# Values of three attentions in column strips of the PE array, and retention's scores in row strips

## The chip, the cores and the metric

The program runs on one core of a Trainium2 chip. The metric is the device time of one execution in microseconds; before the change the median of three runs is 8617.28 us (8598.88 to 8664.02). The core has a matrix engine (PE, with its weight loads shown as PEld), a vector engine (DVE), an activation engine (ACT), a general engine (POOL) and DMA queues started from SP and others. Matrix products land in eight PSUM banks of 128 partitions by 512 f32.

## The reference, cut to what matters

The model is a tower of four layers over 64 sequences of 128 tokens, width 128, 8 heads of 16. Each layer is an attention and an expert block, both added to h. The change touches three attentions: the hashed one of layer 1, retention in layer 2, and the relative one of layer 3. Their relevant products:

```python
# layer 1: per head and sequence, after the sort is undone as counts and masks
bo = jnp.einsum('bnij,bnje->bnie', probs, bv)
# layer 2, retention, q, k, v complex; decay mask g ** (n - m) for n >= m
scores = jnp.einsum('bhse,bhte->bhst', q, k) * _decay_mask(s)
y = jnp.einsum('bhst,bhte->bhse', scores, v).real
# layer 3
attn = jax.nn.softmax(logits, axis=3)
wv = jnp.einsum('bhij,bhdj->bhdi', attn, v)
wve = jnp.einsum('bhij,dij->bhdi', attn, rpe_v)
```

## The kernel before, in words

The program is a chain of phases. Each attention phase is a hardware loop of 16 iterations, one for a group of G = 4 sequences (N = 512 columns). In it every engine has its own instruction list; the order is written by hand, and engines wait for each other by semaphore counts. `Front` makes the layernorm of the next group (`f.dve`, `f.pool`, `f.pe`, `f.act`) in the middle of the present one.

**Layer 1** (`lsh_attend`). A unit is four (sequence, head) pairs; there are 8 units per iteration. On PE a unit is: window, filler products and counts for the next unit, turn (transposes of the probabilities, L1759), dots of the unit after the next (L1737), values (L1770: four products of a 128x128 weight, the turned probabilities `pT`, with 17 moving columns). After unit 7 come the turn of the next group's layernorm and its projections; ACT copies and squares them, DVE sums the squares, POOL takes the power, DVE scales the keys, and PE turns them at the top of the next iteration.

**Retention.** `project(i + 1)` writes q, k and two more products to banks 1 to 6. ACT copies k to `kT` (L2120) and q to `qm`, four times per tile, each copy scaled by `slot`, which keeps only the 32 rows of one of four head slots (L2123). A product of scores (L2073) has the full 128 rows of `kT` of one sequence as weights and 4 x 128 columns of `qm`: the zeros in `qm` separate the heads. There are four per sequence (two tiles by two parts), each into a bank of its own, and DVE multiplies each bank by the decay into `sT` (L2169). Values (L2081) are 16 products per sequence, weights 128x128 of `sT`, 16 moving columns of `vv`. PE's list runs scores(0), scores(1), values(0), scores(2), values(1), scores(3), turn, values(2), values(3), project. DVE's list makes the gate after its 4th product, and the next group's layernorm after its 8th. Then mean, centring, squares, POOL's power (L2028), scaling, PE's turn (L2097) and the output product.

**Relative attention.** PE's list: distances in 32x32 tiles (L2382), contents in 32-row strips (L2396), turns of the probabilities (L2408), values (L2424: 32 products per iteration, weights 128x128 of `probT`, 16 columns of `vt`), the next group's turn and projections (L2350), `wve` in 32-column strips (L2433), `o2` by 32x32 tiles (L2444), and the output norm.

An f32 product appears in the trace as two records, each with its weight load.

## Time and profile before

| | |
|---|---|
| median of three runs | 8617.28 us |
| lowest, highest | 8598.88, 8664.02 us |
| profiled execution | 8596.47 us, span 8594.6 us |
| PE, DVE, ACT, POOL busy | 5297.2, 4716.8, 2088.1, 1379.9 us |
| mean granted clock of PE | 0.683 of full |

The busy time of an engine is the sum over its instructions; it doesn't say which of it lies on the path. A stretch table adds for each stage the granted clock: 1.00 is 2.4 GHz, 0.50 is 1.2 GHz, and a value between them is a stretch with both. A timeline merges neighbouring records of one line into one row, with the idle time before it and what ended it in brackets.

### The profile page before, as it was taken

The numbers are of one execution on the slowest core, as the hardware profiler recorded it, in microseconds if no ns is written. First come the engines' busy times: TensorE is split into PE (matmuls) and PEld (weight loads), VectorE is DVE, ScalarE is ACT, GpSimd is POOL, SyncE is SP. The second block draws the span as 40 slices with busy tenths as digits, with TensorE's granted clock in tenths as the row PEclk, the third lists the DMA queues.
The fourth block names the chain that finished last, engine by engine and source line by source line (L and its number), as shares of the span: only waits on it lengthen the run. The fifth ranks groups of instructions, "written<-read, shape, count | busy, mean of one in ns | idle before, by whom it ended". The sixth has DMA issues, their size and how long they took to land. (4 is left out here: it accounts for less than half of the span.)

```text
span 8594.6 us, 107373 instructions
## 1 busy us (share of the span) xinstructions
PE 5297.2 (62%) x36392; PEld 4048.2 (47%) x36459; DVE 4716.8 (55%) x11971; ACT 2088.1 (24%) x4914; POOL 1379.9 (16%) x1403
## 2 busy tenths in 40 slices
PE   5777777768322220277777636888875656656585
PEld 3666666656211110145455435566564544445453
DVE  2556665562599999866666634344442333333545
ACT  1333333322000000033333212122123233332221
POOL 0000000016400000011111155111133000000155
PEclk9777777767655555577777668888867555555587
DMA  2000000005200000000000036000034111121144
GB/s 100 0 0 0 0 0 0 0 2 174 74 1 1 1 4 3 1 0 0 0 0 0 0 113 195 6 0 0 0 109 129 45 54 59 46 68 46 30 157 132
DMA packets 228098, 332.80 MB, mean 39 GB/s; under 512 B 33559, under 2 KB 145119, under 8 KB 226143
## 3 DMA queue, kind: packets, MB, share of 16 engines
q1 hardware_dynamic: 165727, 227.49, 8.7%
q0 software_dynamic: 28672, 58.78, 2.3%
q10 hardware_dynamic: 33408, 42.48, 1.4%
q8 instruction: 203, 3.33, 0.2%
q14 instruction: 88, 0.72, 0.0%
HBM read 197.00 MB, written 131.63 MB: 38 GB/s over the span
## 5 line engine op out<-in xcount | busy, mean ns | idle before, releaser
L509 POOL DMA_INDIRECT moe_ygot<-slot_y,moe_slot x448 | 427.3, 954 | 434.7 <-DMA slot_y<-moe_ybuf 231.3
L499 POOL DMA_INDIRECT slot_x<-moe_xn,moe_slot x448 | 433.6, 968 | 236.2 <-issue 135.2
L587 PE MATMUL bank<-moe_xT,moe_wbuf 128*128 128x256 f32 (+1 forms) x1296 | 442.2, 476 | 0.8 <-issue 0.6
L1081 PE MATMUL bank<-nys_yt,nys_um 128*128 128x128 f32 (+1 forms) x3072 | 394.9, 295 | 77.4 <-DVE nys_um L1291 77.4
L1081 PEld LDWEIGHTS bank<-nys_yt,nys_um 128*128 128x128 f32 x3072 | 389.9, 211 | 83.5 <-DVE nys_um L1291 83.5
L595 PEld LDWEIGHTS bank<-moe_wbuf,moe_hid 128*128 128x128 f32 x2960 | 366.4, 192 | 50.4 <-issue 43.1
L595 PE MATMUL bank<-moe_wbuf,moe_hid 128*128 128x128 f32 x2960 | 367.5, 275 | 0.0
L171 PE MATMUL bank<-const_ident 128*128 128x1 bf16 x353 | 65.0, 184 | 452.1 <-DVE lsk_hot L1511 247.4
L1291 DVE SCALAR_TENSOR_TENSOR nys_um<-nys_yt,nys_two 64x256 f32<-64x256 f32 x768 | 322.4, 420 | 38.2 <-ACT nys_yt L1162 17.1
L1878 DVE TENSOR_TENSOR lsa_hot<-lsa_ramp,lsa_places 128x512 bf16<-128x512 bf16 x520 | 325.0, 686 | 2.4
L833 DVE COPY moe_ybuf<-bank 128x256 f32<-128x256 f32 (+1 forms) x232 | 123.1, 531 | 364.1 <-PE bank L595 364.0
L2569 DVE TENSOR_TENSOR rel_prob<-bank,rel_e_in 128x256 f32<-128x256 f32 x256 | 90.7, 416 | 388.7 <-PE bank L2396 279.0
L171 PEld LDWEIGHTS bank<-const_ident 128*128 128x128 bf16 x353 | 38.1, 108 | 563.4 <-DVE lsk_hot L1511 270.4
L165 PE MATMUL bank<-const_ones,const_ident 128*128 128x512 bf16 x848 | 297.2, 479 | 8.1 <-issue 3.6
L587 PEld LDWEIGHTS bank<-moe_xT,moe_wbuf 128*128 128x128 f32 x1296 | 231.4, 193 | 103.7 <-issue 90.9
L2081 PEld LDWEIGHTS bank<-ret_vv,ret_sT 128*128 128x128 f32 x2048 | 267.6, 214 | 15.3 <-issue 15.3
L139 POOL TENSOR_TENSOR nysf_ln_rstd<-nysf_ln_veps,const_minus_half 128x4 f32<-128x4 f32 x17 | 17.2, 1010 | 1589.5 <-DVE nysf_ln_veps L128 1589.5
L2081 PE MATMUL bank<-ret_vv,ret_sT 128*128 128x16 f32 x2048 | 264.8, 278 | 0.0
L1591 PE MATMUL bank<-const_ident,lss_token 128*128 128x128 f32 x16 | 4.5, 438 | 396.0 <-DVE lss_token L1580 396.0
L1162 ACT ACTIVATE nys_yt<-bank 128x512 f32<-128x512 f32 x320 | 191.2, 598 | 221.5 <-PE bank L1081 221.5
L2482 ACT ACTIVATE rel_prob<-rel_prob,rel_peak 128x128 f32<-128x128 f32 x512 | 197.7, 387 | 189.4 <-DVE rel_peak L2573 189.4
L2547 DVE BATCH_NORM_STATS2 rel_stats<-bank 128x6 f32<-128x128 f32 x340 | 74.6, 285 | 301.2 <-PE bank L2350 300.8
(453 smaller groups left out, 12942.4 us busy)
## 6 DMA issues: line engine op xcount, KB each, us to landing
e_dram<-rel_e_out SPq DMA_DIRECT2D x64, 640.0 KB
rel_e_in<-e_dram SPq DMA_DIRECT2D x256, 128.0 KB
moe_wbuf<-in_moe_pack SPq DMA_DIRECT2D x94, 256.0 KB
moe_wbuf<-in_moe_pack SPq DMA_DIRECT2D x46, 514.0 KB
moe_xbuf<-slot_x SPq DMA_DIRECT2D x92, 256.0 KB
slot_y<-moe_ybuf ACTq DMA_DIRECT2D x92, 256.0 KB
moe_xbuf<-slot_x SPq DMA_DIRECT2D x140, 128.0 KB
slot_y<-moe_ybuf ACTq DMA_DIRECT2D x140, 128.0 KB
```

What stands on the lines that cost most here:

```text
L165: nc.tensor.matmul(s.ps[bank][:, :], s.ident16[:, :], bc(s.ones16[:, :].unsqueeze(1), [P, 4, P]), start=True, stop=True)
L499: nc.gpsimd.indirect_dma_start(out=s.xs[p][0:BLOCKS[p][1] * B, :], out_offset=bass.IndirectOffsetOnAxis(ap=slot[:, p, t:t + 1], axis=0), i ...
L509: nc.gpsimd.indirect_dma_start(out=ygot[:, n % Y_GOT, :], out_offset=None, in_=s.ys[p][0:BLOCKS[p][1] * B, :], in_offset=bass.IndirectOffs ...
L587: t.matmul(s.ps[LANES[k % len(LANES)]][:, 0:B], wbuf[:, g % W_BUFS, c * P:(c + 1) * P], xT[:, g % 2, 0:B], start=True, stop=True).then_inc ...
L595: mm = t.matmul(s.ps[5 + g % 2][:, c * P:(c + 1) * P], hid[:, g % 2, n, c * P:(c + 1) * P], wbuf[:, g % W_BUFS, AT2 + n * P:AT2 + (n + 1) ...
L833: v.tensor_copy(ybuf[:, g % Y_BUFS, :, :].rearrange("p c d -> p (c d)"), s.ps[5 + g % 2][:, 0:B]).then_inc(y_ready, 1)
L1081: mm = t.matmul(s.ps[1 + b][:, k * 2 * M:k * 2 * M + width * M], um[:, b * K + k, :, :].rearrange("p h m -> p (h m)"), yt[:, b * K + k, 0: ...
L1162: act(yt[:, pairs, :, :], product, ACT.Copy).then_inc(yt_ready, 1)
L1291: last = v.scalar_tensor_tensor(um[rows, b * K:(b + 1) * K, h, :], yt[rows, b * K:(b + 1) * K, 1, :], -1.0, bc(two[rows, :].unsqueeze(1), ...
L1878: c.done(v.tensor_tensor(hot[:, m, :, :].rearrange("p (o t) n -> p o t n", o=2), bc(ramp16[:, :].unsqueeze(1).unsqueeze(1), [P, 2, 2, P]), ...
L2081: mm = t.matmul(s.ps[2][:, at:at + DH], sT[:, b % 2, head // HALF, part, head % HALF, :], vv[:, b, head, part, :], start=part == 0, stop=p ...
L2482: last = act(prob[:, b % 2, k, :], prob[:, b % 2, k, :], ACT.Exp, bias=peak[:, b % 2, k:k + 1], accum_out=total[:, b, k:k + 1])
```

## The change

In the values of all three attentions the one 128-column weight is cut into four of 32 columns. Each strip of weights, 128 rows by 32 columns, is a product of its own at its own column position of the array, and writes its 32 partitions of the bank; moving data and sums are the same. The number of these products is four times as large.

In retention q is copied once (`qT`) and not masked. A product of scores takes 32 rows of `kT` and of `qT`, one head slot, with 128 moving columns, at that row position of the array. So 16 products of 128 columns replace four of 512. A bank now belongs to a row position and holds two tiles by two parts; scores go in two pairs of banks, and each pair waits until both of its banks were multiplied. DVE's product takes one bank as before, but its decay is read for two heads (one in each tile) and its result is spread over both tiles. `slot` and its making go.

```diff
--- before.py
+++ after.py
@@ -26,6 +26,7 @@
 HEADS = 8
 DH = P // HEADS
 VOCAB = 44
+STRIPS = [slice(32 * c, 32 * c + 32) for c in range(4)]
 LN_EPS = 1e-5
 
 
@@ -1767,7 +1768,9 @@
                         for n, b, tile, k in heads(u):
                             head = 4 * tile + k // 2
                             at = ((b % 2) * HEADS + head) * V
-                            mm = t.matmul(s.ps[6][:, at:at + V], pT[:, u % 2, n, :], va[:, b, head, :], start=True, stop=True)
+                            for strip in STRIPS:
+                                mm = t.matmul(s.ps[6][strip, at:at + V], pT[:, u % 2, n, strip], va[:, b, head, :],
+                                              start=True, stop=True, tile_position=(0, strip.start))
                         mm.then_inc(pv_done, 1)
 
                     window(0)
@@ -1982,9 +1985,8 @@
         decay = q.sb("decay", [P, HEADS, P])
         gn_scale = q.sb("gn_scale", [P, P])
         gn_bias = q.sb("gn_bias", [P, P])
-        qm = q.sb("qm", [P, 2, HALF, N])
+        qT = q.sb("qT", [P, 2, N])
         kT = q.sb("kT", [P, 2, 2, N])
-        slot = q.sb("slot", [P, HALF])
         vv = q.sb("vv", [P, G, HEADS, 2, DH])
         sT = q.sb("sT", [P, 2, 2, 2, HALF, P])
         sig = q.sb("sig", [P, N])
@@ -2031,7 +2033,7 @@
             @block.tensor
             def _(eng):
                 t = nc.tensor
-                eng.wait_ge(weights, 10)
+                eng.wait_ge(weights, 9)
 
                 def project(i):
 
@@ -2065,21 +2067,29 @@
                     def scores(b):
 
                         cols = slice(b * P, (b + 1) * P)
-                        for tile in range(2):
-                            for part in range(2):
-                                n = 2 * tile + part
-                                if b >= 1:
-                                    eng.wait_ge(decayed, i * UNITS + 4 * (b - 1) + n + 1)
-                                t.matmul(s.ps[SCORE_BANKS[n]][:, :], kT[:, part, tile, cols], qm[:, tile, :, cols],
-                                         start=True, stop=True).then_inc(scored, 1)
+                        for pair in ((0, 1), (2, 3)):
+                            if b >= 1:
+                                eng.wait_ge(decayed, i * UNITS + 4 * (b - 1) + pair[1] + 1)
+                            for tile in range(2):
+                                for part in range(2):
+                                    at = (2 * tile + part) * P
+                                    for r in pair:
+                                        rows = slice(32 * r, 32 * r + 32)
+                                        mm = t.matmul(s.ps[SCORE_BANKS[r]][:, at:at + P], kT[rows, part, tile, cols],
+                                                      qT[rows, tile, cols], start=True, stop=True)
+                                        if tile and part:
+                                            mm.then_inc(scored, 1)
 
                     def values(b):
                         eng.wait_ge(decayed, i * UNITS + 4 * b + 4)
                         for head in range(HEADS):
                             at = (b * HEADS + head) * DH
                             for part in range(2):
-                                mm = t.matmul(s.ps[2][:, at:at + DH], sT[:, b % 2, head // HALF, part, head % HALF, :],
-                                              vv[:, b, head, part, :], start=part == 0, stop=part == 1)
+                                for strip in STRIPS:
+                                    mm = t.matmul(s.ps[2][strip, at:at + DH],
+                                                  sT[:, b % 2, head // HALF, part, head % HALF, strip],
+                                                  vv[:, b, head, part, :], start=part == 0, stop=part == 1,
+                                                  tile_position=(0, strip.start))
                         mm.then_inc(y_part, 1)
 
                     eng.wait_ge(act_copied, i * 6 + 6)
@@ -2108,7 +2118,7 @@
             @block.scalar
             def _(eng):
                 act = nc.scalar.activation
-                eng.wait_ge(weights, 10)
+                eng.wait_ge(weights, 9)
 
                 def copy_qk(i):
                     eng.wait_ge(scored, i * UNITS)
@@ -2116,12 +2126,7 @@
                         for tile in range(2):
                             eng.wait_ge(projected, i * 6 + 2 * n + tile + 1)
                             bank = s.ps[1 + 2 * n + tile][:, :]
-                            if n:
-                                last = act(kT[:, n - 1, tile, :], bank, ACT.Copy)
-                            else:
-                                for r in range(HALF):
-                                    last = act(qm[:, tile, r, :], bank, ACT.Copy, scale=slot[:, r:r + 1])
-                            last.then_inc(act_copied, 1)
+                            act(kT[:, n - 1, tile, :] if n else qT[:, tile, :], bank, ACT.Copy).then_inc(act_copied, 1)
 
                 f.act(eng, 0)
                 copy_qk(0)
@@ -2151,8 +2156,6 @@
                         v.scalar_tensor_tensor(wide[:, n, :, to, :], bc(src, [P, HEADS, DH]), sign,
                                                bc(m, [P, HEADS, DH]), ALU.mult, ALU.mult).then_inc(weights, 1)
                 v.tensor_copy(w_re[:, :, :], w_raw[:, :, :, 0]).then_inc(weights, 1)
-                pairs = s.ident[:, :].rearrange("p (k c) -> p k c", k=HALF)
-                v.tensor_reduce(slot[:, :], pairs, AX, ALU.max).then_inc(weights, 1)
                 f.dve(eng, 0)
                 with eng.Fori(0, s.groups) as i:
                     c = Chain(eng, own, i, 6)
@@ -2165,9 +2168,10 @@
                         b, r = divmod(u, 4)
                         eng.wait_ge(scored, i * UNITS + u + 1)
                         eng.wait_ge(y_part, i * G + max(b - 1, 0))
-                        tile, part = divmod(r, 2)
-                        v.tensor_tensor(sT[:, b % 2, tile, part, :, :], s.ps[SCORE_BANKS[r]][:, :].rearrange("p (k t) -> p k t", k=HALF),
-                                        decay[:, HALF * tile:HALF * (tile + 1), :], ALU.mult).then_inc(decayed, 1)
+                        by_tile = decay[:, :, :].rearrange("p (w k) t -> p w k t", w=2)[:, :, r, :]
+                        v.tensor_tensor(sT[:, b % 2, :, :, r, :],
+                                        s.ps[SCORE_BANKS[r]][:, :].rearrange("p (w c t) -> p w c t", w=2, c=2),
+                                        bc(by_tile.unsqueeze(2), [P, 2, 2, P]), ALU.mult).then_inc(decayed, 1)
                         if u == 7:
                             f.dve(eng, i + 1)
                         if u == 3:
@@ -2421,8 +2425,9 @@
 
                     eng.wait_ge(probT_ready, i * 8 + 8)
                     for n in range(PAIRS):
-                        t.matmul(s.ps[3][:, n * DH:(n + 1) * DH], probT[:, n, :], vt[:, n * DH:(n + 1) * DH],
-                                 start=n == 0, stop=False, skip_group_check=True)
+                        for strip in STRIPS:
+                            t.matmul(s.ps[3][strip, n * DH:(n + 1) * DH], probT[:, n, strip], vt[:, n * DH:(n + 1) * DH],
+                                     start=n == 0, stop=False, skip_group_check=True, tile_position=(0, strip.start))
                     eng.wait_ge(summed, i * 16 + 16)
                     f.pe(eng, i + 1)
                     project(i + 1)```

PE in retention, from scores(0) to the second sequence's values. In the list before (L2073 is a product of scores, L2081 of values, L2072 sets the count that is waited for):

```order
L2073 MATMUL bank<-ret_qm,ret_kT 128x512 x4
L2072 ISA
L2073 MATMUL bank<-ret_qm,ret_kT 128x512
L2072 REGISTER_ALU
L2073 MATMUL bank<-ret_qm,ret_kT 128x512
L2072 REGISTER_ALU
L2073 MATMUL bank<-ret_qm,ret_kT 128x512
L2072 REGISTER_ALU
L2073 MATMUL bank<-ret_qm,ret_kT 128x512
L2081 MATMUL bank<-ret_vv,ret_sT 128x16 x16
```

In the list of the change, where L2078 is scores and L2089 values:

```order
L2078 MATMUL bank<-ret_qT,ret_kT 128x128 x16
L2072 ISA
L2078 MATMUL bank<-ret_qT,ret_kT 128x128 x8
L2072 REGISTER_ALU
L2078 MATMUL bank<-ret_qT,ret_kT 128x128 x8
L2089 MATMUL bank<-ret_vv,ret_sT 32x16 x64
```

Scores of a sequence have two waits for DVE in place of four, each ahead of eight products, and the values are 64 products in place of 16.

ACT in retention, the copies of q and k for the next group. Before:

```order
L2117 ISA
L2123 ACTIVATE ret_qm<-bank,ret_slot 128x512 x4
L2117 REGISTER_ALU
L2123 ACTIVATE ret_qm<-bank,ret_slot 128x512 x4
L2117 REGISTER_ALU
L2120 ACTIVATE ret_kT<-bank 128x512
```

In the change:

```order
L2127 ISA
L2129 ACTIVATE ret_qT<-bank 128x512
L2127 REGISTER_ALU
L2129 ACTIVATE ret_qT<-bank 128x512
L2127 REGISTER_ALU
L2129 ACTIVATE ret_kT<-bank 128x512
```

Six of the twelve copies of an iteration are gone; the rest stand where they stood (three more copies of k follow in both).

## Rows read from the trace of the kernel before

**Rows 1.** Page, busy us of each engine, share of the span, instructions.

```profile
PE 5297.2 (62%) x36392; PEld 4048.2 (47%) x36459; DVE 4716.8 (55%) x11971; ACT 2088.1 (24%) x4914; POOL 1379.9 (16%) x1403
```

**Rows 2.** Stages: us; busy and instructions per engine; granted clock; DMA share; GB/s.

```profile
3600.00:4900.00 1300.00, 960.53 (x4688) 649.86 (x4752) 850.06 (x1601) 445.45 (x1056) 208.11 (x289) 0.74 0.00 0
5400.00:6220.00 820.00, 722.82 (x3257) 505.88 (x3255) 338.32 (x687) 167.66 (x276) 102.97 (x32) 0.83 0.00 0
6600.00:8050.00 1450.00, 863.61 (x13366) 667.98 (x13366) 510.51 (x1946) 463.82 (x1685) 93.35 (x50) 0.58 0.18 54
```

**Rows 3.** Timeline of PE, one retention iteration: start, us, line, shapes, records.

```profile
5455.53 7.13 PE L2073 MATMUL bank<-ret_qm,ret_kT 128*128 128x512 f32 x16
5462.50 3.64 PE L2081 MATMUL bank<-ret_vv,ret_sT 128*128 128x16 f32 x32
...
5476.95 9.04 PE L2081 MATMUL bank<-ret_vv,ret_sT 128*128 128x16 f32 x64
```

**Rows 4.** Waits in retention: us in total, times, longest.

```profile
DVE ret_mean L2179 <- PE bank L2081: 141.6, 16, 9.1
```

**Rows 5.** Groups in retention: busy us, mean ns, then idle before.

```profile
L2169 DVE TENSOR_TENSOR ret_sT<-bank,ret_decay 128x512 f32<-128x512 f32 x256 | 175.3, 690 | 113.6 <-PE bank L2073 109.8
```

**Rows 6.** Timeline, all engines, same retention iteration.

```profile
5463.31 0.86 DVE L123 BATCH_NORM_STATS2 retf_ln_stats<-const_h 128x6 f32 x4
...
5465.91 1.12 DVE L132 TENSOR_SCALAR retf_xn<-const_h,retf_ln_mv,retf_ln_rstd 128x128 f32 x4 [1.12 <-POOL retf_ln_rstd L139]
...
5489.34 5.43 POOL L2028 TENSOR_TENSOR ret_rstd<-ret_var,const_minus_half 128x32 f32<-128x32 f32 x1 [23.46 <-DVE ret_var L2187]
...
5490.01 4.74 ACT L2123 ACTIVATE ret_qm<-bank,ret_slot 128x512 f32<-128x512 f32 x8 [1.68 <-PE bank L2044]
...
5494.59 2.11 ACT L2120 ACTIVATE ret_kT<-bank 128x512 f32<-128x512 f32 x4
...
5497.73 0.66 PE L2097 MATMUL bank<-const_ident,ret_sig 128*128 128x128 f32 x4 [2.26 <-DVE ret_sig L2197]
```

**Rows 7.** Timeline of PE, one iteration of relative attention.

```profile
6644.45 1.24 PE L2396 MATMUL bank<-rel_proj 32*128 32x128 f32 x16 [5.29 <-ACT rel_e_out L2493]
...
6672.19 13.84 PE L2424 MATMUL bank<-rel_vt,rel_probT 128*128 128x16 f32 x64 [0.78 <-DVE rel_probT L2622]
...
6687.65 7.58 PE L2350 MATMUL bank<-relf_xT,rel_wide 128*128 128x512 f32 x10 [0.69 <-ACT relf_xT L155]
6695.16 4.78 PE L2433 MATMUL bank<-rel_tv,rel_probT 128*32 128x16 f32 x247
6700.38 0.34 PE L2433 MATMUL bank<-rel_tv,rel_probT 128*32 128x16 f32 x9 [0.43 <-issue]
...
6701.54 1.89 PE L2444 MATMUL bank<-const_ident,rel_o 32*32 32x32 f32 x116
```

**Rows 8.** Granted clock (the number before the last two) in four stretches.

```profile
5455.50:5462.50 7.00, 7.00 (x18) 3.15 (x17) 5.21 (x8) 0.60 (x1) 0.00 (x0) 1.00 0.00 0
5476.90:5486.00 9.10, 9.09 (x66) 8.98 (x64) 0.51 (x1) 0.60 (x1) 0.00 (x0) 0.78 0.00 0
6672.20:6685.00 12.80, 12.80 (x60) 12.80 (x61) 0.20 (x1) 0.00 (x0) 0.00 (x0) 0.50 0.00 1
6695.20:6701.00 5.80, 5.37 (x259) 5.19 (x258) 2.78 (x28) 0.21 (x1) 0.00 (x0) 1.00 0.01 3
```

**Rows 9.** Timeline of PE, layer 1, first two units of an iteration.

```profile
3780.44 1.89 PE L1770 MATMUL bank<-lsa_va,lsa_pT 128*128 128x17 f32 x8
...
3786.33 1.15 PE L1737 MATMUL bank<-lsa_kT,lsa_qT 32*128 32x128 f32 x8
3787.41 1.07 PE L1770 MATMUL bank<-lsa_va,lsa_pT 128*128 128x17 f32 x8
```

**Rows 10.** Waits in layer 1's attention: us in total, times, longest.

```profile
DVE lsa_z L1952 <- ACT lsa_z L1844: 132.6, 64, 3.4
...
DVE lsa_norm L1891 <- ACT lsa_square L1813: 101.8, 16, 7.2
```

## The prediction, made before the changed kernel had run

> **What bounds the kernel now.** I first read the busy line of the page, which says only that no engine is full over the whole span [rows 1]. The table of stages comes next, because the change touches three of them [rows 2]: the attention of layer 1 (PE 960.53 of 1300 us, mean granted clock 0.74), retention (PE 722.82 of 820) and relative attention (863.61 of 1450, clock 0.58). So each stage has to be followed iteration by iteration; all three loop 16 times over groups of four sequences.
>
> In retention, the timeline of PE shows one closed stretch from the first score record at 5455.53 to the last value record at 5476.95 + 9.04 = 5485.99, or 30.46 us, with PE never idle [rows 3]. A score record of 512 columns comes every 7.13/16 = 0.44 us, a value record of 16 columns every 3.64/32 = 114 ns. (Every f32 matmul shows as two records, each with its weight load.) DVE waits for the end of this stretch 16 times, 8.85 us each, 141.6 us in all [rows 4], and its 256 decay products of 690 ns hide under PE [rows 5]. Behind the stretch POOL's 5.43 us power holds the chain, not ACT: the copies of q and k end at 5494.59 + 2.11 = 5496.70, and PE's next transposes start at 5497.73 after DVE [rows 6].
>
> In relative attention the values take 13.84 us for 64 records, 216 ns each, the same in each of the 16 iterations [rows 7]. What follows (turn, projections, the 4.78 us of L2433, L2444) starts when the thing before ends, so the stretch is on the path. In layer 1 the values of a unit take 1.89 us at the lower clock or 1.07 us at the higher [rows 9]. The loop there is mostly paced by DVE, but DVE waits 132.6 us for ACT's exponentials and 101.8 us for ACT's squares, and both have PE's values somewhere ahead of them [rows 10].
>
> **The change part by part.**
>
> *Price of a column strip.* The trace has it: L2433 is already 128 rows by 32 columns with 16 moving columns, four strips in turn, and 247 records take 4.78 us, 19.4 ns each [rows 7]. Four strips, the work of one full record, cost 77 ns against 114 at the higher clock and 216 at the lower. L2433 was at clock 1.00 (2.4 GHz) [rows 8], so for the lower level the bounds are 19.4 ns (something else than the array sets the spacing) and 38.8 ns (everything doubles). L2433 reads its weights with a stride and the new strips read 32 neighbours, so they might reach L2444's spacing, (6701.54 to 6703.43, 116 records) 16 ns, or less. I take 19.4, because width, rows and moving columns are the same.
>
> The Trainium skill, page "TensorEngine Tiling (Array Packing)", section "Instruction Overhead", speaks against this: each matmul carries about 60 cycles, a free dimension of 1 lasts as long as one of 60, and one should not take a tiling factor "from a dimension that's already small". By it, at 2.4 GHz, a record costs 25 ns and four strips 100 ns, so that values in retention would cost 3.2 us per sequence instead of 2.5 and relative attention's at least 6.4; the sum as an estimate would be some 45 us smaller, about 8380. The trace's 19.4 ns contradicts it.
>
> *Price of a row strip.* L1737 uses one row group: 8 records from 3786.33 to 3787.41, 135 ns each at the higher clock [rows 9]. L2396 turns through four groups: 16 records in 1.24 us, at most 78 ns each, at the lower clock [rows 7]. The new scores alternate between two groups. Two running side by side give 135/2 = 68 ns, which I take; the bounds are 135 (no overlap) and 39 (four groups at the higher clock, 78/2). One sequence then costs 32 x 68 ns = 2.2 us of scores, 1.1 for each pair of banks, where it was 3.5.
>
> *Retention, on the path.* PE's own work is 4 x 2.2 + 4 x 2.5 (128 records of 19.4 ns) + 0.45 for the turn = 19.3 us. DVE is no longer covered. A whole pair of banks is now waited for where single banks were, so scores(1) waits for the products of sequence 0 (first result at 1.25 us, 4 x 0.69: done at 4.3), and is over at 5.4 after some 1.0 us of stall. Values(0) run to 7.9, scores(2) to 10.1, values(1) to 12.6. DVE meanwhile makes the gate and the four products of sequence 1 (to 7.8) and then the next group's layernorm, 5463.31 to 5467.03 = 3.7 us [rows 6], so its products of sequence 2 lie from 11.5 to 14.3 and scores(3), queued behind them on PE with values(2) behind it, ends at 15.4. Then turn 15.9, values(2) 18.4, values(3) 20.9. The result is 20.9 against 30.46; the last stretch also no longer takes 9.04 us for 64 full records (7.3 us if the clock had held; it shows 0.78 there [rows 8]).
> Against this stands instruction supply. L2433 stops for 0.43 us "issue" after 247 records [rows 7], and one iteration of relative attention shows three such stops. Retention's stretch grows from 160 records to 128 + 512; I charge 1.2 us. Saved: 30.46 - 22.1 = 8.4 us, times 16 = **134 us**. Bounds: pairs at 135 ns leave 29.9 us (10 us in all); scores at 39 ns and values at 14 ns leave DVE as the bound, 11.0 of products, 4.4 of gate and layernorm, 1.0 and 1.8 at the ends, 18.2 (196 us).
>
> *Moved off ACT.* Eight masked copies of 0.6 us become two. ACT's chain ended 1 us ahead of the transposes [rows 6] with POOL's 5.43 us as cover, so it is worth nothing here. DVE's products keep their 512 elements; the copy of one bank now feeds both tiles, same time. Nothing new waits on DMA.
>
> *Relative attention, on the path.* 256 records replace 64 at clock 0.50. They begin at the lower level; whether they raise it is open, so I take 26 ns, between 19.4 and 38.8: 6.7 us, plus 0.6 for a fetch stop. Saved 13.84 - 7.3 = 6.5 us, **104 us** in all. Bounds: 38.8 ns and 1.0 of stops give 47 us; 14.5 ns, no stop, and projections that start at 2.4 GHz (7.58 us becoming about 6) give 187.
>
> *Layer 1, mostly hidden.* 32 records per unit, 0.62 us. In the middle of an iteration DVE is late anyway and takes it. The last unit is on a chain (values, turn, projections, squares, norm, POOL, keys), worth 0.45 to 1.27 us; the first unit, at the lower clock, holds up PE's window and with it ACT's exponentials. I take 1.5 us per iteration, **24 us** (0 to 48).
>
> Sum: 134 + 104 + 24 = 262. The profiled execution took 8596.47 us, so 8334; I say 8335. The median of the runs, 8617.28, is 0.24% above it, and the lowest, 8598.88, is next to it; the range covers that.
>
> **The rivals.**
>
> *A, the forecast:* 8335, chance 0.81. The bounds of its three terms together are 57 us (10 + 47 + 0) and 431 (196 + 187 + 48), 8539 and 8165; they won't all fall on one side, so its own range is 8210 to 8520.
>
> *B, the clock.* Retention is at 1.00 in its score stretches and fell in the 64-record value stretch (0.78); the values of relative attention never left 0.50 [rows 8]. Scores that use a quarter of the rows could leave the whole retention stretch at 1.2 GHz. Then scores cost 4.35 and values 4.97 us per sequence: 37.3 + 0.9 + 0.5 = 38.7 us, 8.2 more than now, +131; relative attention still gains 47, layer 1 8. Result 8672, 0.9% over the profiled execution. Against: L2433 is held at 1.00 for over 5 us on strips alone. 0.08, half of it slower by over 1%.
>
> *C, no gain from column strips* (the change doesn't do what it says): if four strips take 114 ns, only scores gain. Retention 4 x 5.84 + 0.45 + 1 of stalls + 1.7 of lower clock at the end (9.04 less 7.3) = 26.5, saving 4.0, 64 us: 8532. Against is L2433. 0.08.
>
> *D, a floor per record, the slower side.* On PE's queue in values(), if a record can't leave sooner than 55 ns (a spacing between L2396's 78 and L2433's 19.4), 128 records take 7.0 us: retention 4 x 9.2 + 1.5 = 38.3 us, +125; relative attention 14.1 against 13.84, +4; layer 1 +10: 8735. It decides at 114/4 = 28.5 ns for the values alone, and near 39 ns for retention with its cheaper scores. L2433's 4096 records speak against. 0.03. The Trainium skill's section "Instruction Overhead" (page "TensorEngine Tiling (Array Packing)") points the same way.
>
> **The numbers.** What a measurement of this kernel can tell from no change is about 1%, here below 8531 or above 8703 against the median. A lies below the first; C at its edge counts as same with half of B; D and the other half of B are slower, rounded up for a floor between the two. Faster 0.80, same 0.13, slower 0.07. The range 8210 to 8520 keeps A but its ends; extending it to B and C isn't needed for 8 in 10.
>
> **What would show it.** In the new profile: value strips spaced under 25 ns; retention's stretch from first score to last value near 22 us, with PE now waiting for DVE's products before scores(1) and scores(3); DVE's wait for the values (141.6 us) reduced to a few tens of us; relative values near 7 us; granted clock in retention not under 0.8. I am wrong if the score pairs run one record at a time (32 records in over 4 us), if the clock of retention falls toward 0.5, or if "issue" stops reach several us per iteration.

## The result, and the profile after

The change is faster, and by more than forecast: 8246.77 us (8233.77 to 8263.46, four runs) against 8624.03 (8598.88 to 8664.02, four runs), a ratio of 0.9559 [0.9534, 0.9584]. The profiled execution took 8252.51 us with a span of 8250.8, so 343.8 us of span are gone where 262 were forecast. The time lies inside the range (8210 to 8520).

First the busy line of the page after, as in [rows 1]:

```profile
PE 4825.6 (58%) x50283; PEld 3667.5 (44%) x50283; DVE 4705.0 (57%) x11970; ACT 2036.4 (25%) x4812; POOL 1381.4 (17%) x1403
```

PE has 472 us less work with 13,900 more records, DVE has the same work and now nearly PE's load, and ACT has lost 52 us. To see where the span went, each stage is measured by one line that comes round once in an iteration. The rows give the record's duration (min/median/max), then its first and last start. Before:

```profile
L1714 PE MATMUL bank<-const_ident,lsa_kpad x128: 417/421/477, 3603.9 to 4818.1; 128*128 128x128 f32 x128
```
```profile
L2044 PE MATMUL bank<-retf_xT,ret_wide x204: 592/593/1221, 5392.8 to 6215.5; 128*128 128x512 f32 x102
```
```profile
L2350 PE MATMUL bank<-relf_xT,rel_wide x170: 592/828/1221, 6607.1 to 8026.7; 128*128 128x512 f32 x170
```

After:

```profile
L1715 PE MATMUL bank<-const_ident,lsa_kpad x128: 417/421/477, 3611.6 to 4777.3; 128*128 128x128 f32 x128
```
```profile
L2046 PE MATMUL bank<-retf_xT,ret_wide x204: 592/592/1222, 5344.5 to 5984.2; 128*128 128x512 f32 x102
```
```profile
L2354 PE MATMUL bank<-relf_xT,rel_wide x170: 592/596/1220, 6375.5 to 7683.2; 128*128 128x512 f32 x170
```

From first to last start, layer 1's attention (15 intervals) went from 1214.2 to 1165.7 us, retention (16 intervals) from 822.7 to 639.7, relative attention (16) from 1419.6 to 1307.7. That is 48.5 + 183.0 + 111.9 = 343.4 us, all of the difference. By iteration: 3.2, 11.4 and 7.0 us, against 1.5, 8.4 and 6.5 forecast. (Below, the "length" of a stage is this one.)

**Retention.** Timeline of PE, one iteration at mostly the higher clock, to be laid beside [rows 3]; columns as there, with the idle time before and its releaser in brackets:

```profile
5439.03 1.72 PE L2078 MATMUL bank<-ret_qT,ret_kT 32*128 32x128 f32 x32
5441.56 2.36 PE L2078 MATMUL bank<-ret_qT,ret_kT 32*128 32x128 f32 x32 [0.81 <-DVE ret_sT L2172]
5443.85 1.27 PE L2089 MATMUL bank<-ret_vv,ret_sT 128*32 128x16 f32 x128
5445.05 1.86 PE L2078 MATMUL bank<-ret_qT,ret_kT 32*128 32x128 f32 x32
5446.84 1.27 PE L2089 MATMUL bank<-ret_vv,ret_sT 128*32 128x16 f32 x128
5450.58 3.07 PE L2078 MATMUL bank<-ret_qT,ret_kT 32*128 32x128 f32 x32 [2.47 <-DVE ret_sT L2172]
...
5454.62 3.62 PE L2089 MATMUL bank<-ret_vv,ret_sT 128*32 128x16 f32 x256
```

The stretch runs from 5439.03 to 5454.62 + 3.62 = 5458.24, 19.2 us where it was 30.46. 128 value records of 32 columns start within 1.20 us (5443.85 to 5445.05), 9.4 ns each, where 32 full ones took 3.64 us. 32 score records take 1.79 us, 56 ns each (5445.05 to 5446.84). PE now waits for DVE's products before scores(1) (0.81) and before scores(3) (2.47). Another iteration of the same timeline, where the granted clock fell to the lower level during scores(1) and stayed there:

```profile
5403.06 1.91 PE L2089 MATMUL bank<-ret_vv,ret_sT 128*32 128x16 f32 x128
5404.90 3.10 PE L2078 MATMUL bank<-ret_qT,ret_kT 32*128 32x128 f32 x32
5407.94 1.91 PE L2089 MATMUL bank<-ret_vv,ret_sT 128*32 128x16 f32 x128
```

Scores now take 3.04 us (5404.90 to 5407.94), 95 ns a record, and value strips 1.84 us, 14.4 ns. This stretch, 5397.27 to 5413.85 + 3.62, is 20.2 us, with only the wait of 0.81 us for DVE left in it. The granted clock (third number from the end) in the two stretches, then in the strips of relative attention. The numbers before it are the length and what PE, PEld, DVE, ACT and POOL were busy. The records priced at 9.4 and 56 ns lie at 1.00, those priced at 14.4 and 95 ns at 0.50:

```profile
5439.00:5458.30 19.30, 15.88 (x645) 14.25 (x644) 12.87 (x31) 1.20 (x2) 1.01 (x1) 0.84 0.00 0
5397.20:5417.50 20.30, 19.46 (x645) 17.79 (x644) 12.88 (x31) 1.20 (x2) 1.01 (x1) 0.58 0.00 0
6440.90:6446.30 5.40, 3.86 (x257) 3.72 (x257) 0.28 (x2) 0.00 (x0) 0.00 (x0) 0.50 0.01 3
```

The waits of retention, as [rows 4] (total, times, longest):

```profile
DVE ret_mean L2183 <- PE bank L2089: 52.7, 16, 5.0
...
PE bank L2078 <- DVE ret_sT L2172: 41.5, 28, 2.5
```

DVE's wait for the values went from 141.6 to 52.7 us, and PE waits 41.5 us for DVE, which it did not before.

**Relative attention.** Timeline of PE, one iteration, as [rows 7]:

```profile
6440.97 2.53 PE L2429 MATMUL bank<-rel_vt,rel_probT 128*32 128x16 f32 x171 [0.78 <-DVE rel_probT L2627]
6444.97 1.37 PE L2429 MATMUL bank<-rel_vt,rel_probT 128*32 128x16 f32 x85 [1.47 <-issue]
...
6454.57 3.11 PE L2438 MATMUL bank<-rel_tv,rel_probT 128*32 128x16 f32 x154
6458.67 2.06 PE L2438 MATMUL bank<-rel_tv,rel_probT 128*32 128x16 f32 x102 [0.99 <-issue]
```

The values (L2429) take 5.4 us from first to last record where they took 13.84; 171 records take 2.53 us, 14.8 ns each, and then PE stops 1.47 us on "issue" (the profile's word for a stop for which it shows no releaser). Over the 16 iterations this stop is between 1.10 and 1.72 us. L2438, whose code is unchanged, stops 0.99 us here, but 0.45 to 0.99 over all iterations, against 0.21 to 0.99 before.

**Layer 1.** Timeline of PE, values at the lower and at the higher clock, as [rows 9]:

```profile
3779.69 0.63 PE L1772 MATMUL bank<-lsa_va,lsa_pT 128*32 128x17 f32 x32
...
3785.21 0.45 PE L1772 MATMUL bank<-lsa_va,lsa_pT 128*32 128x17 f32 x32
```

0.63 us for 1.89 and 0.45 for 1.07. DVE's two waits for ACT, as [rows 10] (total, times, longest):

```profile
DVE lsa_z L1955 <- ACT lsa_z L1847: 100.1, 66, 3.4
DVE lsa_norm L1894 <- ACT lsa_square L1816: 77.4, 16, 6.5
```

### The profile page after: what moved, and what is told of

It reads as the page before. It is cut to its first block and busy times, and to the rows that moved or that the text cites. A ratio compares the mean times of both kernels' runs of the same rounds, so it can differ in the third digit from the quotient of the medians.

```text
span 8250.8 us, 134889 instructions
## 1 busy us (share of the span) xinstructions
PE 4825.6 (58%) x50283; PEld 3667.5 (44%) x50283; DVE 4705.0 (57%) x11970; ACT 2036.4 (25%) x4812; POOL 1381.4 (17%) x1403
## 5 line engine op out<-in xcount | busy, mean ns | idle before, releaser
L166 PE MATMUL bank<-const_ones,const_ident 128*128 128x512 bf16 x848 | 295.4, 477 | 0.0
L846 DVE SCALAR_TENSOR_TENSOR const_h<-moe_ygot,moe_gates,const_h 128x128 f32<-128x128 f32 x384 | 125.2, 349 | 185.7 <-DMA moe_ygot<-slot_y,moe_slot 185.7
L1760 PE MATMUL bank<-const_ident,lsa_z 128*128 128x128 f32 x512 | 104.0, 337 | 205.1 <-DVE lsa_z L1955 204.7
L571 PE MATMUL bank<-const_ident,moe_xbuf 128*128 128x128 f32 x648 | 113.4, 282 | 168.8 <-issue 97.4
```

The source lines that it names most:

```text
L166: nc.tensor.matmul(s.ps[bank][:, :], s.ident16[:, :], bc(s.ones16[:, :].unsqueeze(1), [P, 4, P]), start=True, stop=True)
L846: v.scalar_tensor_tensor(hb, ygot[:, n % Y_GOT, :], gates[:, part_k[p], tile:tile + 1], hb, ALU.mult, ALU.add).then_inc(combined, 1)
```

## The experiments

My theory after the result: the column strips, which are cheaper than forecast, carry most of the gain. With them in place the row strips of scores add little, since DVE then bounds retention, though alone I still expected them to gain. The rivals are that each part brings its share, and that row strips cost clock. Four kernels make one part of the change each, and one repeats the change. All stage lengths are taken as above. Not edited, retention was 822.7, 829.2 and 861.3 us long in three kernels and relative attention 1368.1 to 1424.3 in four, so a single stage can be off by some 40 or 50 us.

### One part alone: layer 1

```diff
+ for strip in STRIPS:
+     mm = t.matmul(s.ps[6][strip, at:at + V], pT[:, u % 2, n, strip], va[:, b, head, :], ...)
```

> Only layer 1's values go in column strips. If its part of the gain stands by itself (theory: PE's values are on the path at the first and last units), the loop's period goes from 80.9 us to about 77.7 and the time falls by some 50 us, ratio 0.994. Rival: most of the 52 us seen in that stage come from where the clock happens to rise and fall when the stage starts elsewhere; then the time falls by 24 us or less, 0.997 or above.

Measured: 8505.68 us, 0.9846 [0.9811, 0.9881]. Layer 1's interval went from 80.95 to 77.69 us, the whole 3.2 us of the change. But the ratio is far below the forecast 0.994, mainly because relative attention, whose code is untouched, is 1368.1 long instead of 1419.6. The edit is worth 49 us in its stage, and more than half of this ratio is not the edit's.

Where the 51 us of relative attention went can be read from the transposes ahead of its distances (busy us, mean ns of one, then PE's idle time before it and what ended it), before and in this kernel:

```profile
L2365 PE MATMUL bank<-const_ident,rel_proj 128*128 128x128 f32 x64 | 17.4, 427 | 53.0 <-issue 40.9 <-ACT rel_proj L2471 12.2
```
```profile
L2368 PE MATMUL bank<-const_ident,rel_proj 128*128 128x128 f32 x64 | 17.4, 427 | 27.2 <-DVE const_h L2613 15.0 <-ACT rel_proj L2474 12.2
```

The stops on "issue" are gone from this line, and most of them are not replaced by another wait. Added up over all lines of PE in this stage they are 61.1 us before and 0.9 us here. They are 61.1 us too in the kernel with retention's values alone, where the untouched stage is 1424.3 long, and 0.2 us in the one with retention's scores alone, where it is 1368.1. The same code thus comes with these stops in one program and without them in another. What decides it no run shows.

### One part alone: relative attention

```diff
+ for strip in STRIPS:
+     t.matmul(s.ps[3][strip, n * DH:(n + 1) * DH], probT[:, n, strip], vt[:, n * DH:(n + 1) * DH], ...)
```

> Only relative attention's values go in column strips. Theory: 256 records at about 15 ns and one stop for instructions, 5.3 us in place of 13.84, of which longer stops elsewhere take back 1.5; the stage is 112 us shorter, ratio 0.987. Rival: the shorter stretch is given back further on by DVE's statistics, then under 60 us, 0.993 or above.

Measured: 8502.33 us, 0.9846 [0.9809, 0.9883]. The stage went to 1285.7 (134 less, where 112 were expected), while retention, untouched, rose from 822.7 to 861.3. Its clock is lower: the rows give, for the same stretch of retention's loop, us, busy time by engine, granted clock. Before, and in this kernel:

```profile
5420.00:5960.00 540.00, 474.83 (x2150) 333.08 (x2149) 219.85 (x443) 111.80 (x184) 69.78 (x21) 0.83 0.00 0
```
```profile
5420.00:5960.00 540.00, 475.65 (x2009) 331.88 (x2009) 209.31 (x419) 103.90 (x170) 63.31 (x19) 0.78 0.00 0
```

The code of both is the same; the clock is 0.83 and 0.78. Which level an iteration gets thus depends on more than the stage's own code.

### One part alone: retention's values

```diff
+ for strip in STRIPS:
+     mm = t.matmul(s.ps[2][strip, at:at + DH], sT[:, b % 2, head // HALF, part, head % HALF, strip], ...)
```

> Only retention's values go in column strips; its scores stay masked products of 512 columns. Theory (DVE is the next bound of retention, so the two edits overlap): the stretch is 4 x 3.5 + 4 x 1.2 + 0.5 = 19.4 us, as short as with both edits (19.2), and the time falls by 160 to 180 us, ratio 0.980. Rival (the two edits add up, as their PE time does): 4 x 2.4 = 9.6 us per iteration at most and a fall of about 100 us, 0.988.

Measured: 8436.01 us, 0.9766 [0.9732, 0.9801], and a retention of 653.8 us: 169 of the change's 183. Timeline of PE:

```profile
5539.23 7.03 PE L2074 MATMUL bank<-ret_qm,ret_kT 128*128 128x512 f32 x16
5546.20 1.27 PE L2083 MATMUL bank<-ret_vv,ret_sT 128*32 128x16 f32 x128
5547.40 3.70 PE L2074 MATMUL bank<-ret_qm,ret_kT 128*128 128x512 f32 x8
...
5556.29 2.38 PE L2083 MATMUL bank<-ret_vv,ret_sT 128*32 128x16 f32 x256
```

The stretch is 5539.23 to 5558.67, 19.4 us, with masked scores of 3.7 us a sequence and no wait for DVE at all. It is as short as with both edits. By the starts in the two timelines, row strips save some 5.3 us of scores in a stretch. Of this 3.3 us come back as waits for DVE's products (0.81 and 2.47), and 1.7 us because the turn and the last two sequences' values run at the lower clock there (3.62 us for 256 records against 2.38 here). The copies of the masked q are still in this kernel, and cost nothing: from the first projection behind the stretch to the next transposes it is 9.82 us here, 9.82 in the change and 9.83 before.

### One part alone: retention's scores

```diff
- n = 2 * tile + part
- t.matmul(s.ps[SCORE_BANKS[n]][:, :], kT[:, part, tile, cols], qm[:, tile, :, cols], ...)
+ for r in pair:
+     mm = t.matmul(s.ps[SCORE_BANKS[r]][:, at:at + P], kT[rows, part, tile, cols], qT[rows, tile, cols], ...)
```

> Only retention's scores go in row strips (and q is not masked); values keep the full array. PE work is 4 x 1.8 + 4 x 3.6 + 0.5 = 22 us at the higher clock. Theory (overlap): alone it is worth 5 to 7 us per iteration, 80 to 110 us, ratio 0.989, and with ret_values_only the sum is over the 183 us of both. Rival (the clock goes down when scores use a quarter of the rows): values at 216 ns per record, 28 us for them alone, stretch over 33 us and a time 40 us longer.

Measured: slower, 8682.40 us (ten runs), 1.0056 [1.0038, 1.0075], with a retention of 946.0 us, 123 more than before. The forecast of 80 to 110 us less was wrong and its rival right. The total shows less than the stage does, since untouched relative attention was 51 us shorter in this kernel. Timeline of PE, and the clock of the same stretch as above:

```profile
5528.90 3.27 PE L2076 MATMUL bank<-ret_qT,ret_kT 32*128 32x128 f32 x32 [0.81 <-DVE ret_sT L2167]
5532.10 7.01 PE L2086 MATMUL bank<-ret_vv,ret_sT 128*128 128x16 f32 x32
```

```profile
5420.00:5960.00 540.00, 478.44 (x2738) 417.00 (x2736) 183.89 (x391) 65.58 (x99) 57.89 (x18) 0.61 0.00 0
```

The full-array values take 7.01 us for 32 records where they took 3.64: the granted clock fell during scores(1) and is 0.50 from values(0) to the end of the stretch, and over the loop it is 0.61 instead of 0.83. This is rival B's mechanism. (Its +131 us for retention is close by accident, since it was worked out with value strips.) With the value strips it costs little, since a strip at the lower level takes 14.4 ns against 9.4, while a full record takes 219 against 114.

### The change once more

No edit: the same kernel, measured again.

> The changed kernel once more, as the measure for the other three of this job. Ratio 0.956.

Measured: 8237.08 us, 0.9564 [0.9539, 0.9588]; retention is 640.3 and relative attention 1307.4 long, the first profile's within 1 us (layer 1 is 3.5 us shorter). In these two profiles the stage lengths of one program repeat, and so do the stops on "issue" in relative attention (98.1 and 98.3 us). The 50 us by which untouched stages move thus seem to go with the program rather than with the run.

### Column strips everywhere, masked scores kept

The change without its edits on retention's scores.

> Column strips for the values of all three attentions; retention's scores stay masked products of 512 columns. If the row strips are worth what their PE time says (3.5 us less 1.7 to 3.1 per sequence), this kernel is 50 us or more slower than the changed one: ratio 0.963 or above. If, as ret_values_only and ret_scores_only suggest, the long products keep the clock at its higher level and DVE or the chain behind bounds the rest, it takes the same time: retention 640 to 660 us, ratio 0.955 to 0.960.

Measured in five runs: 8226.32 us (8215.44 to 8229.37), 0.9531 [0.9513, 0.9549]. It is at least as fast as the change; the intervals (0.9534 to 0.9584 and, repeated, 0.9539 to 0.9588 for the change) just overlap. Retention is 652.7 long (13 us more than in the change), relative attention 1283.5 (24 less, with the same code, and 84.9 us of "issue" stops instead of 98.1). So in their own stage the row strips gain about 13 us. The clock of retention:

```profile
5420.00:5960.00 540.00, 434.88 (x7667) 260.62 (x7667) 274.61 (x566) 135.69 (x222) 83.65 (x26) 0.87 0.00 0
```
```profile
5420.00:5960.00 540.00, 404.51 (x8964) 313.29 (x8962) 268.85 (x571) 100.80 (x152) 89.09 (x27) 0.77 0.00 0
```

The first row is this kernel (0.87, PE busy 434.88 us), the second the change (0.77, 404.51). Row strips take away PE work and clock at once. The total gain of the change is had without them.

### All four row groups at once

```diff
- for pair in ((0, 1), (2, 3)):
-     eng.wait_ge(decayed, i * UNITS + 4 * (b - 1) + pair[1] + 1)
+ for pair in ((0, 1, 2, 3),):
+     eng.wait_ge(decayed, i * UNITS + 4 * (b - 1) + pair[-1] + 1)
```

> The changed kernel with retention's scores turning through all four row groups behind one wait for all four banks, in place of two pairs. Theory (two groups side by side already run at about 50 ns per record, the wait for DVE is what counts): scores need 1.5 us for 32 records but start later, the time stays within 10 us of the changed kernel or is a little longer. Rival (pairs run two at a time, four would be twice as fast at 25 ns): 0.8 us less per sequence, 50 us shorter in all, ratio 0.950.

Measured: 8260.47 us, 0.9598 [0.9572, 0.9624], retention 653.3. Timeline of PE:

```profile
5514.46 1.17 PE L2078 MATMUL bank<-ret_qT,ret_kT 32*128 32x128 f32 x32 [2.56 <-DVE ret_sT L2172]
5515.56 1.27 PE L2089 MATMUL bank<-ret_vv,ret_sT 128*32 128x16 f32 x128
5518.19 1.17 PE L2078 MATMUL bank<-ret_qT,ret_kT 32*128 32x128 f32 x32 [1.35 <-DVE ret_sT L2172]
...
5524.21 2.09 PE L2078 MATMUL bank<-ret_qT,ret_kT 32*128 32x128 f32 x32 [3.65 <-DVE ret_sT L2172]
```

A record costs 34 ns by its starts (32 from 5514.46 to 5515.56), against 56 in pairs; the theory had about 50 and the rival 25. The waits for DVE grow to 2.56, 1.35 and 3.65 us. Cheaper scores again turn into longer waits, and the stage is 14 us longer. Groups and wait were changed together here, so that the coarser wait is the reason is argued, not shown.

### What a column strip costs: the unchanged L2438 with neighbouring columns

```diff
- mm = t.matmul(s.ps[4][32 * c:32 * c + 32, m * DH:(m + 1) * DH], probT[:, :, row], ...)
+ mm = t.matmul(s.ps[4][32 * c:32 * c + 32, m * DH:(m + 1) * DH], probT[:, m, 32 * c:32 * c + 32], ...)
```

> The changed kernel with L2438's strips (wve of relative attention) reading 32 neighbouring columns of the turned probabilities as weights instead of 32 that are 128 apart; the relative part of the output is computed from other weights. Theory: the stride of the weights sets the 19.4 ns between these records, so they fall to the 10 ns (clock at 2.4 GHz) or 15 ns (1.2 GHz) of the new values. Rival: the moving rows or the order of the strips set it, and it stays at 19 to 20 ns.

One run, 8206.2 us. Timeline of PE:

```profile
6429.59 1.49 PE L2438 MATMUL bank<-rel_tv,rel_probT 128*32 128x16 f32 x154
6433.05 1.04 PE L2438 MATMUL bank<-rel_tv,rel_probT 128*32 128x16 f32 x102 [1.98 <-issue]
```

154 records take 1.49 us, 9.7 ns, where the strided reading of the same shape takes 3.11 us, 20.2 ns, both at a granted clock of 1.00. The row from which I priced all strips was slow because of how it reads its weights. But the stop after 154 records is now 1.98 us (1.85 to 2.46 over the iterations) where it was 0.45 to 0.99. So of 2.6 us saved in an iteration 1.0 to 1.5 come back as "issue".

### The reverse: new strips that read with a stride

```diff
- t.matmul(s.ps[3][strip, n * DH:(n + 1) * DH], probT[:, n, strip], ...)
+ t.matmul(s.ps[3][strip, n * DH:(n + 1) * DH], probT[:, :, 4 * n + strip.start // 32], ...)
```

> The changed kernel with L2429's strips (values of relative attention) reading 32 columns that are 128 apart instead of 32 neighbours; the values are computed from other weights. Theory: their spacing goes from 14.8 ns to about 20 ns, 256 records take 1.3 us longer, some 20 us in all. Rival: it stays at 14.8 ns.

One run, 8232.1 us. Timeline of PE:

```profile
6427.95 3.73 PE L2429 MATMUL bank<-rel_vt,rel_probT 128*32 128x16 f32 x171 [0.78 <-DVE rel_probT L2627]
6432.10 1.87 PE L2429 MATMUL bank<-rel_vt,rel_probT 128*32 128x16 f32 x85 [0.41 <-issue]
```

171 records take 3.73 us, 21.8 ns each, where neighbouring columns took 2.53, both at a granted clock of 0.50. The stop shrinks from 1.47 to 0.41 us. So the stride costs 7 ns a record, 1.7 us for the 256, and 1.1 of it was hidden by the stop: the values take 6.0 us instead of 5.4. The stage did not become longer for it (1299.5 us against 1307.7, one run), as PE's stops on "issue" in it add up to 72.0 us instead of 98.1.

### The next group's layernorm later

DVE makes it after product 12 instead of 8, and PE turns it before values(3):

```diff
- if u == 7:
+ if u == 11:
      f.dve(eng, i + 1)
- if b == 2:
+ if b == 3:
      f.pe(eng, i + 1)
```

> The changed kernel with the next group's layernorm moved in retention on DVE from after the 8th to after the 12th decay product, and PE's turn of it from before values(2) to before values(3). Theory: PE's 2.47 us wait before scores(3) is DVE's layernorm; moved, it lies beside scores(3) and values(2) and half of it is hidden. The loop is 1.5 to 2.5 us shorter, 24 to 40 us in all, ratio 0.952. Rival: the wait moves to values(3), which then wait for the last four products, and nothing changes, 0.956.

Measured: 8243.25 us, 0.9569 [0.9544, 0.9594], no different from the change; retention 632.1 instead of 640. Timeline of PE:

```profile
5565.05 1.99 PE L2078 MATMUL bank<-ret_qT,ret_kT 32*128 32x128 f32 x32
...
5571.91 1.50 PE L2089 MATMUL bank<-ret_vv,ret_sT 128*32 128x16 f32 x128 [2.06 <-DVE ret_sT L2172]
```

The wait before scores(3) (2.47) is gone, and one of 2.06 us stands before values(3): it mostly moved, as the rival had it. The 24 to 40 us that were expected did not come.

### The layernorm behind all products

`u == 15` on DVE, and PE's turn behind values(3).

> As before, but the layernorm after the 16th product and its turn behind all values. DVE starts the mean 1.9 us after the values are done. Theory: values end some 5 us earlier, 3.7 us of it are given back in front of the mean; 1 to 2 us per iteration shorter, ratio 0.953. Rival: the full 3.7 us stand on the path now and the time is that of the changed kernel or above it, 0.956 to 0.958.

Measured: 8229.58 us (8205.71 to 8252.65), 0.9563 [0.9534, 0.9591]; retention 614.0. Timeline of PE:

```profile
5563.99 1.72 PE L2078 MATMUL bank<-ret_qT,ret_kT 32*128 32x128 f32 x32
...
5576.82 1.27 PE L2089 MATMUL bank<-ret_vv,ret_sT 128*32 128x16 f32 x128 [0.63 <-DVE ret_sT L2171]
5579.69 1.24 PE L147 MATMUL bank<-const_ident,retf_xn 128*128 128x128 f32 x4 [1.60 <-DVE retf_xn L133]
```

The stretch is 5563.99 to 5578.09, 14.1 us, 5 less than in the change, but the turn of the next group's layernorm (1.24) and its wait (1.60) now stand behind it, and PE is idle more. 26 us of the stage are won, as expected; in the total, forecast at 0.953, it can't be told from the change.

### The same with PE kept busy in the two waits

`keep_busy` is the kernel's own helper (L166): bf16 products of 512 columns into a bank whose content nobody reads.

```diff
  project(i + 1)
+ keep_busy(nc, s, 7, 14)
  eng.wait_ge(z_ready, i + 1)
...
+ keep_busy(nc, s, 7, 4)
  eng.wait_ge(h_added, i)
```

> ln_after_16 with fillers on PE in retention: 14 products of 512 columns (bf16, into bank 7, which nobody reads then) between the projections and the wait for z, and 4 ahead of the wait for h. Theory (what is left to win in retention is the clock, which falls while PE waits for POOL's power and then costs 2.07 against 1.16, 3.75 against 1.97, and 3.10 against 1.86 us per sequence of scores): the stage goes from 614 us (its loop at 37 to 41 us) to 16 x 35 = 560, ratio 0.949. Rival (the fillers run at the lower level too and end after z is ready): 2 to 4 us longer per iteration, ratio 0.961 or above.

Measured: 8189.79 us (8180.29 to 8215.86), 0.9498 [0.9477, 0.9520], the fastest kernel of this study; retention 590.9, relative attention 1297.3. Timeline of PE, then the clock of the stretch:

```profile
5522.28 3.19 PE L166 MATMUL bank<-const_ones,const_ident 128*128 128x512 bf16 x14
...
5526.59 1.16 PE L2113 MATMUL bank<-ret_w_re,ret_zT 128*128 128x128 f32 x8 [0.69 <-ACT ret_zT L2144]
...
5528.72 1.99 PE L2057 MATMUL bank<-ret_wide,retf_xT 128*128 128x256 f32 x8
```

```profile
5420.00:5960.00 540.00, 450.12 (x9871) 324.07 (x9869) 299.69 (x738) 103.71 (x158) 96.48 (x35) 0.83 0.00 0
```

The 14 products of L166 fill 3.19 us that were a wait, and what follows starts at the higher level: L2113 1.16 us where the same product took 2.07, L2057 1.99 where it took 3.75. The clock of the stretch is 0.83 against 0.77. The ratio came out as forecast (0.949), but the stage did not: 560 us were expected and 590.9 measured, 23 less than without the fillers. In this iteration the level falls again during scores(1), and 128 value records behind it take 1.91 us, not 1.27. Relative attention is 11 us shorter with the same code. The two profiled spans differ by 23.5 us, the ratios by some 56, so how much of the total is the fillers' is known only within that.

## Why the prediction was right, and where its sizes were off

The forecast case A came true: the three stages gain, PE's stretches were on the path, DVE became the next bound of retention (waits of 0.81 and 2.47 us) and ACT's masked copies were worth nothing (9.82 us behind the stretch with and without them). The saving was 344 us where 262 were forecast, so each term was mis-sized:

- **The price of a column strip** (forecast 19.4 ns, 26 at the lower clock): 9.4 and 14.4 ns. The term that was mis-sized is "I take 19.4, because width, rows and moving columns are the same". The remark beside it, that L2433 reads with a stride, was the answer: read from neighbouring columns that very line comes to 9.7 ns, and read with a stride the new strips come to 21.8. At the higher level the price lay below even the 14 ns that I took as the low end for values in retention.
- **Retention** (forecast 134, measured 183 us; 8.4 against 11.4 per iteration). Values cost 1.2 us a sequence instead of 2.5, 5 us in a stretch. Some of it went into DVE's waits, 0.81 + 2.47 us, at the two places named, and the values of the last two sequences cost 1.8 us each at the lower clock. The charge for instruction supply, 1.2 us an iteration, was not owed: the timeline above has no stop on "issue" among its score and value records, and the value records' stops make 7.1 us over the whole stage.
- **The price of a row strip** (forecast 68 ns in pairs): 56 ns at the higher clock, 95 at the lower. It made little difference: with the old scores the stretch is 19.4 us instead of 19.2, and the stage 13 us longer (the kernel with column strips everywhere).
- **Relative attention** (forecast 104, measured 112). Two errors nearly cancel. The records were cheaper: 14.8 ns against 26, so 3.9 us instead of 6.7, where 13.84 stood. That alone is 159 us over the stage. The stops were longer: one of 0.6 us an iteration was charged, while those of the whole stage grew from 61.1 to 98.1 us. The two together make 122 us, and 112 arrived. I had counted three stops of about 0.4 us in an iteration and overlooked the largest, 2.64 us ahead of L2365. Since the same old code runs with 61.1 us of stops or with nearly none, the measured size depends on what one compares with: unchanged, the stage took 1368.1, 1368.1, 1419.6 and 1424.3 us in four programs, and with the step 1283.5 to 1308.3 in seven, so it is worth between 60 and 141 us. The means, 1395 and 1300, give 95. That 112 lies near the forecast is thus partly luck.
- **Layer 1** (forecast 24, measured 49). Both of DVE's waits for ACT became shorter, 132.6 to 100.1 and 101.8 to 77.4 us, 57 us in all. The saving is not only at the first and last units: in the middle of an iteration one wait was 2.31 us, the same in each iteration looked at, and is now 1.17, where I had called DVE late anyway and the saving lost.
- **The clock** (forecast not under 0.8 in retention): 0.77. Here rival B was right in its mechanism. Row strips of scores take the clock down, from 0.87 to 0.77 between the kernel with column strips everywhere and the change. I had priced it with value strips at 38.8 ns; at 14.4 the lower level costs little, so B's time did not come.
- **Rivals C and D** fell. C gave no gain to column strips, and they carry nearly all of it (49, 134 and 169 us in the three kernels that have them alone). D's floor of 55 ns per record is far from 9.4. The section "Instruction Overhead" of the Trainium skill's page "TensorEngine Tiling (Array Packing)" speaks of about 60 cycles per matmul, 25 ns at 2.4 GHz by my estimate. The trace disagrees: records in column strips start 9.4 ns apart at 2.4 GHz, and 14.4 ns apart at 1.2 GHz.

So the prediction is right on the sign, the bound and the places, but the change was two ideas, and I had both down as gains. Only the column strips are one. The row strips by themselves make the kernel slower (1.0056), and with the column strips they leave the time where it was (0.9559 with them, 0.9531 without).

Two things stay open. Why the same code of relative attention stops for 61 us on "issue" in one program and for under 1 us in another is not known; that these stops make most of the difference of 50 us is read from the waits. And what about the row strips lowers the clock was not separated: few rows, the alternation between groups, or the wait of 0.81 us for DVE that comes with them ahead of scores(1).

## What to carry to other kernels

In this kernel a product with few moving columns is paid for by its weights: before, the weight loads filled 3.54 of the 3.64 us of 32 value records. Cutting a 128-column weight into four column strips made a record 12 times cheaper (114 to 9.4 ns), so the work of one full record costs a third. Before you price such a strip by a row of the trace, see how that row reads its weights. And where a change joins two ideas, run each alone, for a saving on an engine that is about to stop being the bound comes back as waits, and can cost clock on top. Judge each by its own stage, and look at the stages it does not touch: here they moved by up to 50 us.

## What the runs showed of the hardware that I had not expected

- Column strips of f32, 128 rows by 32 columns with 16 moving columns: 9.4 ns from start to start at 2.4 GHz, 14.4 at 1.2 GHz. That is 1.5 times as long and not twice, so at the higher level something besides the array's clock seems to have a part in it.
- Weights read with a stride cost 19.4 and 20.2 ns a record at a granted clock of 1.00 and 21.8 at 0.50, where neighbouring columns cost 9.7 and 14.8.
- Row strips of 32 rows with 128 moving columns: 135 ns a record from one group [rows 9], 56 from two, 34 from four in turn, all at a granted clock of 1.00.
- With scores in row strips the granted clock of retention was 0.61 where masked full-array scores left it at 0.83, with PE busy 478 and 475 us of the 540.
- Among dense small records PE stops on "issue", and the cheaper they are the longer: 1.10 to 1.72 us at 14.8 ns a record and at most 0.52 at 21.8 (L2429), 0.45 to 0.99 us at 20.2 and 1.85 to 2.46 at 9.7 (L2438). The place of the stop goes with the program: the same strips of L2429 stop after 171 records in the change and after 200 in the kernel with relative attention alone (L2426 there). Instructions that arrive at a pace of their own would do this; no run tested that by itself.
- Without such stops the same code of relative attention is some 50 us shorter (1368.1 against 1419.6 and 1424.3 us).
